# Cross-attention and mixture-of-experts kernel: the last units' routing work taken in pieces between the first ten expert blocks, its scatters spread, a second bank for the turned rows

**Trace summary.** One profiled execution on the slowest core, in us unless ns is written; L12 is line 12 of the kernel. 1 busy time (PEld: TensorE's weight loads), 2 busy tenths in 40 slices (PEclk: granted clock), 3 DMA queues, 4 the chain that ended last, 5 costly groups with the idle time before them and its releaser, 6 DMA issues.

```text
span 406.5 us, 9976 instructions
## 1 busy us (share of the span) xinstructions
PE 369.1 (91%) x2608; PEld 341.3 (84%) x2608; DVE 320.8 (79%) x1354; ACT 272.9 (67%) x646; POOL 221.3 (54%) x377
## 2 busy tenths in 40 slices
PE   3589999999999999999999999787997999999950
PEld 2489999999999999999999999676875788888840
DVE  4777889889889899889889899556675777777785
ACT  3156877867867867867867866546774677887740
POOL 6012232575575575565565574337777656666570
PEclk9979999999999999999999999799999999999995
DMA  6873574484584584584484560301222543333677
GB/s 211 251 263 111 192 266 126 176 280 135 191 276 141 187 284 137 185 294 127 183 297 131 179 187 22 91 15 54 73 87 81 125 102 85 85 99 91 216 279 239
DMA packets 57846, 66.65 MB, mean 164 GB/s; under 512 B 5920, under 2 KB 49200, under 8 KB 57792
## 3 DMA queue, kind: packets, MB, share of 16 engines
q1 hardware_dynamic: 51520, 55.15, 42.7%
q0 software_dynamic: 4320, 8.92, 6.6%
q10 hardware_dynamic: 1952, 1.94, 1.4%
HBM read 53.88 MB, written 12.11 MB: 162 GB/s over the span
## 4 chain that ended last, share of the span: by engine, by line
PE 78%; POOL 8%; issue 6%; DVE 4%; DMA 3%; ACT 1%; POOLq 0%; SPq 0%; ACTq 0%
PE ps L1416 24%; PE ps L1381 17%; PE ps L1398 12%; PE ps L1569 9%; PE ps L1597 5%; POOL rows_in L578 3%; POOL parts L651 3%; PE ps L1586 3%; PE ps L1367 2%; PE ps L1542 2%; PE ps L1443 2%; DVE base_all L1318 1%; DVE attention L1312 1%; DMA attention<-parts 1%; PE ps L1436 1%
## 5 line engine op out<-in xcount | busy, mean ns | idle before, releaser
L1416 PE MATMUL ps<-attention,ctx_sb 128*128 128x128 f32 (+1 forms) x832 | 107.6, 278 | 0.0
L1416 PEld LDWEIGHTS ps<-attention,ctx_sb 128*128 128x128 f32 (+1 forms) x832 | 99.0, 192 | 0.0
L651 POOL DMA_INDIRECT parts<-mbias,blk_x x71 | 70.2, 988 | 33.3 <-ACT mbias L845 23.9
L578 POOL DMA_INDIRECT rows_in<-kept,place x64 | 72.6, 1135 | 17.5 <-issue 17.5
L724 ACT ACTIVATE attention<-ps 128x512 f32<-128x512 f32 x96 | 55.6, 596 | 20.8 <-PE ps L1398 20.8
L1398 PE MATMUL ps<-ident,attention 128*128 128x128 f32 (+1 forms) x416 | 65.3, 280 | 0.0
L930 DVE CUSTOM_DVE_ANT_0 attention<-ps,mbias 128x1608 f32<-128x1608 f32 x32 | 58.5, 1828 | 7.9 <-issue 7.2
L709 ACT ACTIVATE attention<-attention,ebias 128x1601 f32<-128x1601 f32 x32 | 52.4, 1636 | 17.9 <-DVE ebias L948 17.7
L545 POOL TENSOR_TENSOR rstd<-ve,minus_half 128x2 f32<-128x2 f32 x32 | 22.9, 715 | 75.9 <-DVE ve L991 75.9
L1381 PE MATMUL ps<-ctxt_high,gt_high 128*128 128x402 f32 x128 | 51.0, 398 | 5.2 <-DVE ctxt_low L1048 3.0
L1398 PEld LDWEIGHTS ps<-ident,attention 128*128 128x128 f32 (+1 forms) x416 | 52.4, 145 | 3.5 <-ACT attention L724 0.4
(11 more groups left out here) (162 smaller groups left out, 789.8 us busy)
## 6 DMA issues: line engine op xcount, KB each, us to landing
ctxt_in<-ctx_cols SPq DMA_DIRECT2D x16, 800.5 KB
ctx_sb<-ctx_rows SPq DMA_DIRECT2D x16, 768.0 KB
mbias<-mbias_dram SPq DMA_DIRECT2D x15, 800.5 KB, 5.6
blk_x<-rows_in SPq DMA_DIRECT2D x71, 65.0 KB, 1.9
attention<-parts SPq DMA_DIRECT2D x6, 512.0 KB, 4.9
x_in<-x SPq DMA_DIRECT2D x16, 128.0 KB, 2.1
wup_in<-w_up_t SPq DMA_DIRECT2D x8, 256.0 KB
out<-base_all ACTq DMA_DIRECT2D x6, 256.0 KB, 2.4
```

The costliest lines, as they stand in the source:

```text
L578: pool.indirect_dma_start(rows_in, bass.IndirectOffsetOnAxis(ap=place[:, c, u:u + 1], axis=0), kept[:, u % KEPT, c], None).then_inc(s_scat ...
L651: pool.indirect_dma_start(parts, bass.IndirectOffsetOnAxis(ap=blk_x[:, m % XR, D:D + 1].bitcast(I32), axis=0), blk_y[:, m % YR], None).the ...
L1416: last = pe.matmul(ps_o[:, 0:P], ctx_sb[0:n, j, t], probs_t[0:n, t * P:(t + 1) * P], start=t == 0, stop=t == KT - 1)
```

**Timings so far.**

- median of three runs: 409.93 us
- the profiled execution: 408.3 us, span 406.5 us (1.8 us lie outside the span)
- TensorE busy: 369.1 us, 91% of the span
- VectorE, ScalarE, GpSimd busy: 320.8, 272.9 and 221.3 us (79%, 67%, 54%)
- mean granted TensorE clock: 0.965 of 2.4 GHz
- first products of the scores / last slot with attention ends / last result: about 12 / 269 / 390 us

**Computes.**

```python
# x [16, 256, 128], ctx [16, 1601, 128], mask [16, 1601]
xn = layernorm(x)
Q = xn @ Wq + bq; K = ctx @ Wk + bk; V = ctx @ Wv + bv
scores = where(mask == 0, -1e9, Q K^T / sqrt(128))
x = x + softmax(scores) @ V
h = layernorm(x)
xr = rms_norm(h, norm_scale)
top2, idx = top_k(xr @ w_router.T, 2)          # 8 experts
weights = softmax(top2)
u, gate = split(w_up[idx] @ xr)                # 512 -> 2 x 256
down = w_down[idx] @ (u * silu(gate))
out = x + h + sum over the two choices of weights * down
```

**Patch.**

1. `LATE_SLOTS` is gone. Slot 31 still stands behind step 0. What slots 32 to 34 held stands in pieces behind the steps (`late(m)` on each engine), and GpSimd keeps slot 32 ahead of send 0 and slot 33 ahead of send 3.
2. GpSimd scatters n = 56 to 63 one at a time, ahead of sends 8, 11, 14, 17, 20, 23, 26 and 29; it counts the last batch ahead of send 7.
3. Block 1 is turned into bank 1 of PSUM and not into bank 0, so the turns of blocks 1 and 2 wait for less.
4. At the start: GpSimd clears `filler` behind its tables and not ahead of them; VectorE does `ln1(0, 1)` (the norm of the second sequence) ahead of the first maximum; ScalarE splits the second sequence's columns ahead of the first exponential.

```diff
-    LATE_SLOTS = [0, 2, 6, 9]
...
+        def rows_bank(m):
+            return 1 if m == 1 else 0
...
             for m in range(NB + 3):
                 step(m)
-                if m in LATE_SLOTS:
-                    u = UNITS - 1 + LATE_SLOTS.index(m)
-                    slot(u // 4, u % 4)
+                if m == 0:
+                    slot(PAIRS - 1, 3)
+                late(m)
...
# GpSimd, start
-            pool.memset(filler[:], 0.0).then_inc(s_filler, 1)
             pool.memset(ones[:], 1.0).then_inc(s_tables, 1)
...
             pool.tensor_copy(before_r[:], before[:]).then_inc(s_tables, 1)
+            pool.memset(filler[:], 0.0).then_inc(s_filler, 1)
             rstd_of_x(0, 1)
...
# GpSimd, experts
-                if m + 2 == LATE_SLOTS[3]:
-                    for n in range(TOP_K + 1):
-                        scatter(TOP_K * (UNITS - 4) + 1 + n)
-                if m == LAST_RANK:
-                    for n in range(2 * TOP_K):
-                        scatter(TOP_K * (UNITS - 2) + n)
+                if m == 3:
+                    slot(UNITS + 1)
+                if m == 7:
+                    count_batch(B - 1)
+                    name_results(B - 1)
+                n = m - 8
+                if n >= 0 and n % 3 == 0 and n // 3 < 4 * TOP_K:
+                    scatter(TOP_K * (UNITS - 4) + n // 3)
                 send_result(m)
...
# ScalarE, start
-            exp_unit(0, 0)
             split_ctxt(0, 1)
+            exp_unit(0, 0)
...
# ScalarE, behind step(m)
+                if m == 1: norm_unit(UNITS - 2)
+                if m == 2: copy_turned_row(UNITS - 2); add_skip(UNITS - 2)
+                if m == 3: norm_unit(UNITS - 1)
+                if m == 5: second_gate(UNITS - 2); copy_turned_row(UNITS - 1); add_skip(UNITS - 1)
+                if m == 8: second_gate(UNITS - 1)
...
# VectorE, start
             query_bias(0, 0)
+            ln1(0, 1)
             dve.wait_ge(s_mfirst, 1)
             maximum(0, 0)
             bias_sum(0, 0)
             bias(0, 0)
-            ln1(0, 1)
...
# VectorE, behind step(m): 1: post_sum, post, ln2_stats, ln2_moments, ln2_var of unit 31
#                             and the gates of unit 29, interleaved
#                          4, 7: best, best_index, best_difference, best_number of 30, 31
#                          6, 9: gates of 30, 31
#                          10: find_places(B - 2)
...
# TensorE
-                wait(pe, s_xt_low, m)
-                pe.transpose(ps[:, 0, 0:P], blk_x[:, m % XR, 0:D], ident[:]).then_inc(s_bxt, 1)
+                if m > 1:
+                    pe.wait_ge(s_xt_low, 1 if m == 2 else m)
+                pe.transpose(ps[:, rows_bank(m), 0:P], blk_x[:, m % XR, 0:D], ident[:]).then_inc(s_bxt, 1)
...
+                if m == 1: attend(UNITS - 1)
+                if m in (2, 5): turn_row(UNITS - 2 + (m - 2) // 3)
+                if m in (3, 6): route(PAIRS - 1, 2 + (m - 3) // 3)
+                if m == 9: rank_batch(B - 2)
```

More of the change, by code:

```diff
@@ L363, in is_unit, with run @@
             return not isinstance(u, int) or 0 <= u < UNITS
+        def rows_bank(m):
+            return 1 if m == 1 else 0
         def is_block(m):
             return not isinstance(m, int) or 0 <= m < NB
-        def run(eng, slot, before_steps, step):
+        def run(eng, slot, before_steps, step, late):
             for u in range(UNITS - 1):
@@ L622, in _ @@
             pool.tensor_copy(before_r[:], before[:]).then_inc(s_tables, 1)
+            pool.memset(filler[:], 0.0).then_inc(s_filler, 1)
             rstd_of_x(0, 1)
+            pool.wait_ge(s_filler, 1)
+            pool.iota(filler[:, :, D].bitcast(I32), pattern=[[P, FILLS]], base=TOP_K * TOK,
+                      channel_multiplier=1).then_inc(s_filler, 1)
             pool.wait_ge(s_consts, N_CONSTS)
@@ L636, in slot @@
                         name_results(b - 2)
-                    if b >= 3 and u != 2 * B + 2:
+                    if b >= 3:
                         scatter(4 * (b - 3) + 1)
@@ L655, in _ @@
                 slot(u)
[L656 to L658 removed]
+            slot(UNITS - 1)
+            slot(UNITS)
             for m in range(NB):
[L660 to L667 removed]
+                if m == 3:
[6 more added lines that the diff above has]
+                    scatter(TOP_K * (UNITS - 4) + n // 3)
                 send_result(m)
@@ L846, in step, with late @@
                                    scale=blk_x[:, n % XR, D + 1:D + 2]).then_inc(s_y2, 1)
-            run(act, slot, before_steps, step)
+            def late(m):
+                if m == 1:
+                    norm_unit(UNITS - 2)
+                if m == 2:
+                    copy_turned_row(UNITS - 2)
+                    add_skip(UNITS - 2)
+                if m == 3:
+                    norm_unit(UNITS - 1)
+                if m == 5:
+                    second_gate(UNITS - 2)
+                    copy_turned_row(UNITS - 1)
+                    add_skip(UNITS - 1)
+                if m == 8:
+                    second_gate(UNITS - 1)
+            run(act, slot, before_steps, step, late)
             for n in range(FIRST_CHUNKS):
@@ L1339, in before_steps, with late @@
                     split_block(m)
-            run(dve, slot, before_steps, step)
+            def late(m):
+                i = PAIRS - 1
+                if m == 1:
+                    post_sum(i, 3)
+                    post(i, 3)
+                    gates_sum(i, 1)
+                    ln2_stats(i, 3)
+                    gates_hot(i, 1)
+                    ln2_moments(i, 3)
+                    gates_first(i, 1)
+                    ln2_var(i, 3)
+                    gates_second(i, 1)
+                if m in (4, 7):
+                    k = 2 + (m - 4) // 3
+                    best(i, k)
+                    best_index(i, k)
+                    best_difference(i, k)
+                    best_number(i, k)
+                if m in (6, 9):
+                    k = 2 + (m - 6) // 3
+                    gates_sum(i, k)
+                    gates_hot(i, k)
+                    gates_first(i, k)
+                    gates_second(i, k)
+                if m == 10:
+                    find_places(B - 2)
+            run(dve, slot, before_steps, step, late)
             for n in range(2 * len(CHUNKS)):
@@ L1613, in before_steps, with late @@
                     turn_block(m)
-            run(pe, slot, before_steps, step)
+            def late(m):
+                if m == 1:
+                    attend(UNITS - 1)
+                if m in (2, 5):
+                    turn_row(UNITS - 2 + (m - 2) // 3)
+                if m in (3, 6):
+                    route(PAIRS - 1, 2 + (m - 3) // 3)
+                if m == 9:
+                    rank_batch(B - 2)
+            run(pe, slot, before_steps, step, late)
 def kernel(x, ctx_1024, mask_BxS2_ik0, L0_xattn_Wq, L0_xattn_bq, L0_xattn_Wk, L0_xattn_bk, L0_xattn_Wv,
```

9 lines of the change are left out of this document (3 added, 6 removed).

**Outcome.** The edit saved 2.6% of the run time.

The changed kernel takes 399.62 us, the median of four runs (398.59 to 400.46), beside 409.85 us for the kernel before in the same comparison: ratio 0.9737, 95% interval 0.9704 to 0.9771. The forecast was 400.2 us. One run of a kernel in the experiments (e4, packed scatters) took 615.8 us at a mean granted clock of 0.566 and is left out of its median. The changed kernel's profiled execution took 398.59 us with a span of 396.7 us, 9.8 us less than before.

A forecast was written before the change was run, and what follows sets the result against it. TensorE was taken as the bound almost throughout the attention, GpSimd's indirect DMAs before step 22. Start 1.0 + seam 1.0 + steps 1 to 12 3.0 + gap 4.7 = 9.7 us: median 409.9 becomes 400.2; 8-in-10 range 396.5 to 405.0.

The forecast's parts named there:

- What bounds: In the attention TensorE is the chain almost throughout; from 275.53 us GpSimd's indirect DMAs are, until send 12 at 307.79.
- Start: Before the attention: earlier norm and split of the second sequence and later filler clearing win 1.0 us, between 0.3 and 2.
- The filler's share: At the start: clearing `filler` behind the tables brings the first score at most 0.5 us sooner.
- Seam: First turn of a block to first up product: one round of turn, copy, difference goes, 1.3 us, taken as 1.0.
- rival C: At the seam TensorE's clock stays at 2.4 GHz: 2.4 us more won, 397.8 us; chance 0.13.
- Steps 1 to 12: Attention steps 1 to 12: pieces instead of slots cut the excess from 6.3 to 3.4 us; 3.0 won, between 1 and 4.5.
- The wait ahead of step 3: TensorE waits about 1.2 us for `xt_low`, behind VectorE's large piece after step 1.
- The gap: At step 22: the wait for a load (3.3 us) and the low clock behind it (1.5) go; taken as 4.7, between 0 and 4.8.
- What is late next: Send 29, needed for step 39: goes out at 59.1 us behind step 1, wanted at 60.4, 1.3 us to spare.
- B: Rival: the gap moves to blocks 24 to 41, about step 39; 4.7 us are not won, 404.9 us; chance 0.14.
- D: Rival: only start and seam win, pieces delay steps like the slots and the gap moves; 2.0 us, 407.9 us; chance 0.09.
- E: Rival: GpSimd issues indirect DMAs slower beside more VectorE work, 1.94 instead of 1.27 us each; 418.8 us; chance 0.04.

The follow-up runs named there:

- e4: The changed kernel with the last eight scatters packed again in two groups of four, ahead of sends 8 and 12; 404.70 us.
- e3: The changed kernel with all turned blocks in bank 0 and the old waits; 399.89 us.
- c2: The changed kernel with all turned blocks in bank 0 and the old waits, measured once more; 400.46 us.
- e5: The kernel before with only scatters 57 to 63 spread, one each ahead of sends 8, 11 and so on to 26; 406.07 us.
- e2: The changed kernel with the start as before (filler clearing, second sequence's norm and column split in their old places); 400.19 us.
- c3: The changed kernel with the start as before, measured once more; 401.36 us.
- e9: The changed kernel with VectorE's four long table pieces cut in thirds and unit 29's gate instructions moved behind step 2; 397.67 us.
- c4: The changed kernel with table pieces in thirds and unit 29's gates behind step 2, measured once more; 397.95 us.
- e10: The kernel before with only the second bank for block 1 added; 408.0 us.
- e6: The changed kernel with only the clearing of `filler` back ahead of the tables; 399.3 us.

**Why the prediction was right, point by point.**

- **What bounds.** Right. GpSimd's queue was the chain from 275 to 310 us and is not in it any more.
- **Start, 1.0 us (0.3 to 2).** Measured 1.52 in the profile, and 1.5 by undoing it. The times foretold for the maximum (16.9), the split's end (18.6; it was 18.30) and the turn (21.1) came within 0.3 us. What I missed is behind the turn, which came 1.0 sooner as foretold: the clock rose sooner too. The score product at 24.13 takes 0.35 us, where that of before at 25.91 still took 0.54. It is no chance of one execution: these products are back at 0.35 us by 24.8 us in all nine traces with the new start, and before 26.0 us in none of the five with the old one. The filler's share was put at up to 0.5 and is 0.2 to 0.3 at the first scores. Timelines of TensorE, the changed kernel and the one before:

```profile
24.13 0.35 PE L1427 MATMUL ps<-ctxt_high,gt_low 128*128 128x402 f32 x1
```

```profile
25.91 0.54 PE L1381 MATMUL ps<-ctxt_low,gt_high 128*128 128x402 f32 x1
```

- **Seam, 1.0 us.** Measured 2.48: 1.22 for the round, which was put at 1.3; the 1.30 us that stay hold in each of ten traces with two banks (1.29 or 1.30), and where all of it ran at the high clock the round was worth 1.08 (2.38 in e3, c2 and e5). The other part is 1.26 for slot 31 at the high clock. That second part is rival C, put at 2.4 us and a chance of 0.13. It came, at half the size, in part since slot 31 also waits for ScalarE's copies: at the high clock TensorE stood idle there for 0.30 and 0.42 us.
- **Steps 1 to 12, 3.0 us.** Measured 2.73; the terms of the prediction add up to 2.9 (6.3 less 3.4). The wait ahead of step 3 was put at 1.2 and is 1.25. The small pieces and TensorE's own products were put at 2.2 together; the rest of the excess (20.09 less 11 x 1.50 and 1.33 for step 3) is 2.3.
- **The gap, 4.7 us.** The step that failed in size. GpSimd's queue was foretold to 0.3 us: send 0 at 8.8 behind step 1 (8.60), send 12 at 29.9 (29.75), send 29 at 59.1 (59.06), the clock right and no wait for a load. But the count of 1.5 us for step 22 and 3.0 for the two behind it left out that VectorE's table pieces stand behind steps 20 and 22. In the old gap the first of them was hidden; without the gap it costs step 22 0.76 us (2.26). The second costs step 24 0.9 us in both kernels, and had hidden most of the low clock: of the 1.5 us put down to the clock 0.67 were to be won. In place of 4.8 the gap was worth 3.2, by the trace and by e5, and 0.3 came from steps 13 to 21. The prediction also treated the gap as a term of its own, of the same size whatever the others won; with the scatters still packed, e4 lost 5.5 us there.
- **What is late next.** Nothing: step 39 had 2.6 us to spare for send 29 (1.3 foretold; the row at 341.60 that was read for step 39 lies 0.25 us behind its first up product, 341.35). B, D and E did not happen; all indirect DMAs from 273.45 to 329 us stand 1.27 us apart, but for the count.
- **The sum.** 9.7 foretold, 9.8 measured. It is as near as that because the seam's clock (1.3 us more than the term) and the gap (1.2 less) cancel; the terms were each right to 0.3 to 1.5 us. That the sum hit to 0.1 us is luck.

What stays open is what the low clock at the seam depends on. With two banks slot 31 had the high clock throughout in eight of ten traces (7.1 us; 7.71 and 7.98 in the two others), with one bank in one of four (7.08; 8.34, 7.70 and 7.85). That points to the bank, yet identical kernels (e2 and c3, e9 and c4) gave both, behind the same idleness of TensorE (1.3 and 0.7 us), so neither "always" nor "by chance alone" holds.

**What to carry to other kernels.**

Where a queue runs without a gap, count its instructions up to the one that is waited for, and compare the instant of that one with the latest that the ring of buffers allows; this foretold sends to 0.3 us over 60 us, and where the gap would go. Before you write down a gap's whole length as gain, look what other engines do within it: work that the gap hid (here a 0.9 us piece of a table) shows as soon as it is gone. Nor is the worth of such an edit the same in every kernel: the packed scatters cost 3.4 us in the kernel before and 5.5 us where the steps in front of the gap had become faster. And on an engine that is in the loop of each step, free time by busy share is not room: a piece of 0.4 us in a step with 0.4 us of idle time cost 0.2 us on average and up to 0.4.

**What the runs showed of the hardware that I had not expected.**

- **The low clock moves to the next idle place.** When the second bank kept it off slot 31 in the kernel before (e10), and when it held there by itself (e5), it came behind slot 33 and cost 1.3 us there; in the kernel before, where it came at the seam, the same waits of slot 33 left the clock high. In the changed kernel slot 33's waits are gone and the seam has a round less, and still the low clock came at the seam in two traces (c3, c4). So what one idle place costs cannot be read off by itself: in e10 1.4 of the 2.5 us came back at the next.
- **The record of the granted clock is not reliable at the start.** In all 14 traces the clock from 12 to 14 us is recorded as full while the score products take the 0.54 us of the low clock, and in five of them this lasts until 23 us or longer. In e6 the clock from 16 to 24 us is recorded as full, while each score product takes the 0.54 us of the low clock (0.35 at the high one). Windows and timeline of TensorE of that kernel:

```profile
20.00:22.00 2.00, 2.00 (x10) 1.86 (x9) 0.92 (x1) 1.17 (x3) 0.00 (x0) 1.00 0.93 291
```

```profile
20.21 0.54 PE L1427 MATMUL ps<-ctxt_low,gt_high 128*128 128x402 f32 x1
```

The durations decide there, not the clock column.
